# Layer 3 attention: one transposing transfer per tile for both parts of the exponentials

### Which function is being tuned?

```python
x = xn                                   # [1, 2048, 128]
q = (x @ Wq).reshape(B, N, H, Dh).transpose(0, 2, 1, 3)      # H = 16, Dh = 64
k = kv[..., :H * Dh].reshape(B, N, H, Dh).transpose(0, 2, 1, 3)
v = kv[..., H * Dh:].reshape(B, N, H, Dh).transpose(0, 2, 1, 3)
s = jnp.einsum('bhid,bhjd->bhij', q * scale, k)
gm = jax.lax.stop_gradient(jnp.max(s, axis=-1, keepdims=True))
causal_mask = jnp.triu(jnp.ones((N, N), bool), 1)
p = jnp.where(causal_mask, 0.0, jnp.exp(s - gm))
num = jnp.einsum('bhij,bhjd->bhid', p, v)
out = num / (jnp.sum(p, axis=-1, keepdims=True) + EPS)
return out.transpose(0, 2, 1, 3).reshape(B, N, H * Dh) @ Wo + bo
```

### What was edited?

The two f16 parts of a tile lie one behind the other in one buffer (`p_parts`), n blocks of the high part and then n of the low part, and one transposing DMA turns both, issued once the low part is written. The semaphores of the two transposes become one set: ScalarE's high part and GpSimd's low part wait for the same transfer of the earlier tile, and TensorE waits once per tile. The buffers have the same size in sum.

```diff
@@ -2467,8 +2467,7 @@
             qs2, kh2, kl2 = (sb(n, [P, 2, TOK], F16) for n in ("q_pair", "k_high", "k_low"))
             v2 = sb("v_pair", [P, 2, NT, VW + 1], F16)
             p32 = sb("p", [P, 2, BLOCKS, P])
-            ph, pl = sb("p_high", [P, 2, BLOCKS, P], F16), sb("p_low", [P, 2, BLOCKS, P], F16)
-            pTh, pTl = sb("pT_high", [P, 2, BLOCKS, P], F16), sb("pT_low", [P, 2, BLOCKS, P], F16)
+            parts, parts_T = (sb(n, [P, 2, 2 * BLOCKS, P], F16) for n in ("p_parts", "pT_parts"))
             tri = sb("past", [P, P])
             mx, bias = sb("half_max", [P, 2, 2]), sb("exp_bias", [P, NT])
             raw = sb("o_raw", [P, 2, NT, VW])
@@ -2478,12 +2477,12 @@
             o_pair = ps[:, OBANK, :].rearrange("p (r c) -> p r c", r=2)
             with stage(nc, "wv_loaded", "w_loaded0", "w_loaded1", "const_set", "q_raw", "k_raw", "v_raw", "q_high", "q_low", "k_highs",
-                       "p_high", "p_low", "hT0", "hT1", "hT2", "hT3", "lT0", "lT1", "lT2", "lT3",
+                       "p_high", "p_low", "pT0", "pT1", "pT2", "pT3",
...
-                    hT0, hT1, hT2, hT3, lT0, lT1, lT2, lT3, summed, o_out, den_set, den_inverted, o_summed, o_ready,
+                    pT0, pT1, pT2, pT3, summed, o_out, den_set, den_inverted, o_summed, o_ready,
...
 
                 wo = m.xn[:, 0:H * DH].rearrange("p (k n) -> p k n", n=P)
@@ -2501,15 +2500,18 @@
 
                     return o_all[:, k, PLACE0[c]:PLACE0[c] + 7:2, :, :].rearrange("p n r d -> p n (r d)")
 
-                high_turned, low_turned = (hT0, hT1, hT2, hT3), (lT0, lT1, lT2, lT3)
+                turned_parts = (pT0, pT1, pT2, pT3)
+                high_of = lambda b0, n: slice(2 * b0, 2 * b0 + n)
+                low_of = lambda b0, n: slice(2 * b0 + n, 2 * b0 + 2 * n)
+                both_of = lambda b0, n: slice(2 * b0, 2 * b0 + 2 * n)
                 turns_by = lambda p: 16 * (p // 4 + 1)
                 PER_SLOT = NT // 4
 
-                def turned_before(eng, turned, at, p):
+                def turned_before(eng, at, p):
 
                     for before in held_by(p):
                         now, _, b = shift(at, 0, before)
-                        wait(eng, turned[b % 4], now(16 * PER_SLOT, turns_by(b)))
+                        wait(eng, turned_parts[b % 4], now(16 * PER_SLOT, turns_by(b)))
 
                 @block.sync
                 def _(sp):
@@ -2518,18 +2520,12 @@
                             for r in range(2):
                                 sp.dma_start(dst[:, h % 2, r, :], src[:, ds(h * DH, DH)]).then_inc((w_loaded0, w_loaded1)[h % 2], 16)
 
-                    def turn_high(at, p):
-                        buf, b0, n = place(p)
-                        wait(sp, p_high, at(NT, p + 1))
-                        wait(sp, summed, at(PAIRS, p // 2 + 1 - 2))
-                        sp.dma_start_transpose(pTh[:, buf, b0:b0 + n, :], flat(ph[:, buf, b0:b0 + n, :]))\
-                          .then_inc(high_turned[p % 4], 16)
-
-                    def turn_low(at, p):
+                    def turn_parts(at, p):
                         buf, b0, n = place(p)
                         wait(sp, p_low, at(NT, p + 1))
-                        sp.dma_start_transpose(pTl[:, buf, b0:b0 + n, :], flat(pl[:, buf, b0:b0 + n, :]))\
-                          .then_inc(low_turned[p % 4], 16)
+                        wait(sp, summed, at(PAIRS, p // 2 + 1 - 2))
+                        sp.dma_start_transpose(parts_T[:, buf, both_of(b0, n), :], flat(parts[:, buf, both_of(b0, n), :]))\
+                          .then_inc(turned_parts[p % 4], 16)
 
                     def prologue(at):
                         sp.dma_start(wv[:], inp["L3_attn_Wkv"][:, ds(H * DH, H * DH)]).then_inc(wv_loaded, 16)
@@ -2539,8 +2535,7 @@
                     def head(at, par, h, first, last):
                         for p in range(NT):
                             if not first or p >= 1:
-                                turn_low(*shift(at, par, p - 1)[::2])
-                            turn_high(at, p)
+                                turn_parts(*shift(at, par, p - 1)[::2])
                             if p == 0 and last:
                                 sp.wait_ge(q_raw, NCH * H)
                                 sp.wait_ge(k_raw, NCH * H)
@@ -2550,7 +2545,7 @@
                                 load(h + 2)
 
                     def epilogue(at):
-                        turn_low(*shift(at, 0, -1)[::2])
+                        turn_parts(*shift(at, 0, -1)[::2])
 
                     heads_in_line(prologue, head, epilogue)
 
@@ -2578,9 +2573,9 @@
                     def low(at, p):
                         buf, b0, n = place(p)
                         wait(pool, p_high, at(NT, p + 1))
-                        turned_before(pool, low_turned, at, p)
-                        pool.tensor_tensor(flat(pl[:, buf, b0:b0 + n, :]), flat(p32[:, buf, b0:b0 + n, :]),
-                                           flat(ph[:, buf, b0:b0 + n, :]), ALU.subtract).then_inc(p_low, 1)
+                        turned_before(pool, at, p)
+                        pool.tensor_tensor(flat(parts[:, buf, low_of(b0, n), :]), flat(p32[:, buf, b0:b0 + n, :]),
+                                           flat(parts[:, buf, high_of(b0, n), :]), ALU.subtract).then_inc(p_low, 1)
 
                     def prologue(at):
                         pool.wait_ge(r.stored, 16 * EXPERTS)
@@ -2675,14 +2670,14 @@
                         mine = work[piece * len(work) // pieces:(piece + 1) * len(work) // pieces]
                         for p, part, b in mine:
                             buf, b0, n = place(p)
-                            if b == 0:
-                                wait(pe, (high_turned, low_turned)[part][p % 4], at(16 * PER_SLOT, turns_by(p)))
+                            if b == 0 and part == 0:
+                                wait(pe, turned_parts[p % 4], at(16 * PER_SLOT, turns_by(p)))
                             if (p, part, b) == work[0]:
                                 wait(pe, o_out, at(PAIRS, pair))
                                 if pair == 0:
                                     wait(pe, const_set, 3)
                                     wait(pe, v_copied, at(4, 4))
-                            mm = pe.matmul(o_pair[:, p % 2, 0:VW], (pTh, pTl)[part][:, buf, b0 + b, :], v2[:, par, b, 0:VW],
+                            mm = pe.matmul(o_pair[:, p % 2, 0:VW], parts_T[:, buf, 2 * b0 + part * n + b, :], v2[:, par, b, 0:VW],
                                            start=(part == 0 and b == 0), stop=(part == 1 and b == n - 1))
                         if piece == pieces - 1:
                             mm.then_inc(summed, 1)
@@ -2805,8 +2800,8 @@
                     def split(at, p):
                         buf, b0, n = place(p)
                         wait(act, masked, at(NT, p + 1))
-                        turned_before(act, high_turned, at, p)
-                        act.activation(flat(ph[:, buf, b0:b0 + n, :]), flat(p32[:, buf, b0:b0 + n, :]), ACT.Copy)\
+                        turned_before(act, at, p)
+                        act.activation(flat(parts[:, buf, high_of(b0, n), :]), flat(p32[:, buf, b0:b0 + n, :]), ACT.Copy)\
                            .then_inc(p_high, 1)
 
                     def out(at, par, pair):
```

### What did one profiled run look like?

How to read it: one execution, slowest core, us unless ns; L and a number is a source line. 1 busy time by engine, 2 the same in 40 slices (tenths; PEclk the granted TensorE clock), 3 DMA queues, 4 the chain that set the end, 5 groups by cost and what they waited for, 6 DMA issues and landing times. The chain is left out here.

```text
span 1989.1 us, 30683 instructions
## 1 busy us (share of the span) xinstructions
PE 1724.1 (87%) x10623; PEld 1107.6 (56%) x10623; DVE 1417.5 (71%) x2088; ACT 1201.9 (60%) x2047; POOL 1121.0 (56%) x1025
## 2 busy tenths in 40 slices
PE   6738999999878798968789998998999999999988
PEld 2416777789543476624635555555555555555564
DVE  3756777763455898753278888888888888888883
ACT  5573333346436576443378787777777777877760
POOL 2425555523200674113237888788888878888880
PEclk7668999997789999988899999999999999999999
DMA  1303222221100000004119998999998999999992
GB/s 39 84 21 94 68 82 86 83 67 32 27 14 6 8 1 1 1 23 138 48 32 158 158 157 158 161 160 161 162 161 150 156 154 161 168 164 165 160 162 54
DMA packets 632582, 193.21 MB, mean 97 GB/s; under 512 B 591617, under 2 KB 624146, under 8 KB 632414
## 3 DMA queue, kind: packets, MB, share of 16 engines
q1 hardware_dynamic: 624038, 167.69, 46.7%
q0 software_dynamic: 8224, 23.51, 3.9%
q10 hardware_dynamic: 168, 0.06, 0.0%
HBM read 36.96 MB, written 12.55 MB: 25 GB/s over the span
## 5 line engine op out<-in xcount | busy, mean ns | idle before, releaser
L2883 DVE TENSOR_REDUCE half_max<-scores 128x1 f32<-128x1024 f32 x512 | 614.6, 1218 | 134.4 <-PE scores L2665 128.6
L2582 POOL TENSOR_TENSOR p_low<-p,p_high 128x2048 f16<-128x2048 f32 (+15 forms) x256 | 576.1, 2251 | 152.7 <-ACT p_high L2809 131.4
L2665 PE MATMUL scores<-k_high,q_pair 128*128 128x512 f16 x1024 | 304.6, 379 | 67.6 <-ACT p L2794 63.0
L2794 ACT ACTIVATE p<-scores,exp_bias 128x1024 f32<-128x1024 f32 (+7 forms) x384 | 317.4, 861 | 70.7 <-DVE exp_bias L2888 68.3
L2809 ACT ACTIVATE p_high<-p 128x2048 f16<-128x2048 f32 (+15 forms) x256 | 282.6, 1104 | 40.7 <-DMA pT_high<-p_high 32.4
L2665 PE MATMUL scores<-k_low,q_pair 128*128 128x512 f16 x1024 | 304.9, 379 | 0.0
L2685 PEld LDWEIGHTS scores<-v_pair,pT_high 128*128 128x128 f16 x2176 | 150.5, 98 | 102.6 <-issue 61.3
L2685 PE MATMUL scores<-v_pair,pT_low 128*128 128x129 f16 x2176 | 185.2, 221 | 10.8 <-DMA pT_low<-p_low 10.5
L2685 PE MATMUL scores<-v_pair,pT_high 128*128 128x129 f16 x2176 | 187.1, 221 | 3.5 <-DMA pT_high<-p_high 3.4
L2685 PEld LDWEIGHTS scores<-v_pair,pT_low 128*128 128x128 f16 x2176 | 146.2, 98 | 45.9 <-DMA pT_low<-p_low 14.9
L2665 PEld LDWEIGHTS scores<-k_low,q_pair 128*128 128x128 f16 x1024 | 99.2, 97 | 122.2 <-issue 0.8
(11 more groups left out here) (503 smaller groups left out, 3207.0 us busy)
## 6 DMA issues: line engine op xcount, KB each, us to landing
pT_high<-p_high SPq DMA_TRANSPOSE x256, 3.6
pT_low<-p_low SPq DMA_TRANSPOSE x256, 3.7
slots<-zero_row SPq DMA_DIRECT2D x1, 3036.0 KB, 14.3
slot_rows<-slots SPq DMA_DIRECT2D x23, 132.0 KB, 2.3
slots_out<-expert_out SPq DMA_DIRECT2D x23, 128.0 KB, 1.8
w_up<-in_L_ffn_inter_w_dram SPq DMA_DIRECT2D x1, 2048.0 KB
x_tokens<-in_L_attn_x_dram SPq DMA_DIRECT2D x4, 256.0 KB, 3.5
dispatched<-moe_rows SPq DMA_DIRECT2D x1, 1024.0 KB, 10.9
```

What stands on the lines that cost most here:

```text
L2582: pool.tensor_tensor(flat(pl[:, buf, b0:b0 + n, :]), flat(p32[:, buf, b0:b0 + n, :]), flat(ph[:, buf, b0:b0 + n, :]), ALU.subtract).then_i ...
L2665: mm = pe.matmul(ps[:, b.start + i, :], q, k[:, par, cs(2 * half + i)], start=start, stop=not start)
L2794: act.activation(flat(p32[:, buf, b0 + first:b0 + first + w, :]), flat(ps[:, banks(p, half), :])[:, 0:w * P], ACT.Exp, bias=bias[:, p:p + ...
L2883: dve.tensor_reduce(mx[:, p % 2, half:half + 1], flat(ps[:, b[half], :]), AX.X, ALU.max, negate=True)\
```

### How fast was the old version?

| | |
|---|---|
| time, median of 3 runs | 1985.29 us (1982.64 to 1988.27) |
| profiled execution | 1990.92 us, span 1989.1 us |
| busy, share of the span | TensorE 87%, VectorE 71%, ScalarE 60%, GpSimd 56% |
| the scores' maxima (L2883, VectorE) | 614.6 us, 512 of 1218 ns |
| the low part (L2582, GpSimd) | 576.1 us, 256 of 2251 ns |
| the high part (L2809, ScalarE) | 282.6 us, 256 of 1104 ns |
| transposes `pT_high`, `pT_low` | 256 each, median 3.6 and 3.7 us from issue to landing |

### Did it help?

The kernel now needs 1.7% less time.

| | before | changed |
|---|---|---|
| time, median | 1984.28 us (4 runs, 1982.64 to 1988.27) | 1951.48 us (4 runs, 1950.11 to 1956.05) |
| span of the profiled execution | 1989.1 us | 1954.3 us |
| one head, median | 57.1 us | 54.81 us |

The ratio is 0.9832, with an interval of 0.981 to 0.9854: 33 us less. The row "one head" is worked out from the profiled execution of each kernel: the distance from the start of GpSimd's low part of tile 0 to that of the next head, median of 15. Before, the 15 distances lie between 55.4 and 58.6 us; in the changed kernel twelve of them lie between 54.80 and 54.82 us. 2.3 us in each of 16 heads are 37 us, which is the size of the whole gain.

A forecast was written before the change was run, and what follows sets the result against it. The prediction took the queue issuing the transposes as the tight part, no engine being saturated by work alone. It counted about half of 46 us of waits, 23 us, as gain from 1984.28 us: 1962 us, range 1938 to 1992 us.

The forecast's parts named there:

- the queue is late, and it is the queue that ends the waits: Layer 3 attention, second half of a head: the transpose queue runs behind its data; one issue fewer per tile clears the backlog.
- what an issue costs: Transpose queue: about 1.2 us fixed plus 0.06 us per block; a tile's pair about 3.4 us, one issue about 2.2.
- what the waits are worth: Waits for transposes, ScalarE 29.5 us and GpSimd 16.5 us: most should go, about 23 us over the stage counted as gain.
- The bound on the gain: TensorE, 92% busy in layer 3 attention, leaves 67 us in 800 us at most.
- The rival: DMA engines limited by bytes, backlog stays, tile 0 waits for both parts: about 2005 us; slower by over 0.3%: chance 0.17.
- The first half: Transposes in layer 3 attention: bytes, not issues, limit the DMA engines, so the backlog at a head's end stays.
- The second half: Split of tile 0 waits for both parts: about 2 us more twice in each of 16 heads, a third hidden.
- The prediction's worst case: Whole kernel, if bytes limit and tile 0's split waits for both parts: about 2005 us.

### Why was the prediction right, with two sizes off?

The prediction was 1962 us, 1938 to 1992 us; measured were 1951.48 us, 33 us less than before where 23 were forecast.

**The main cause.** SyncE's queue issued 32 transposes in each head of 57.1 us, and an issue holds that queue for about 1.2 us however small it is. The transposes held it for 52.2 us of a head and four loads of weights for 2.2 us; with the short gaps between issues the queue was full but for 0.3 us, its issues started up to 9 us behind their data, and ScalarE, GpSimd and TensorE waited in turn. With one transfer per tile the transposes hold the queue for 43.3 us, it has 8.2 us of room, and a head takes 54.8 us. That this is the cause was shown in both directions. With two transfers put back for every tile, all else as changed, the kernel took 2019.05 us. With half of the bytes in one transfer per tile it took 1948.85 us, and with the same half in 44 short transfers per head 2072.29 us.

**Right: the queue is late, and it is the queue that ends the waits.** The prediction read it from back-to-back issues and from tile 13's low part, whose transfer was issued 5 us behind its data. The trace bears this out: that transfer landed at 1431.14 us, and GpSimd started on tile 0, which waits for it, at 1431.30 us. Moving ScalarE's output copy, worth 15 us in the changed kernel (1936.75 us), was worth nothing measurable in the kernel before (1985.24 us, ratio 0.9995 with an interval of 0.9977 to 1.0012): as long as the queue limits, what the compute loop gains goes into longer waits for transposes.

**Mis-sized: what an issue costs.** A block is 128 x 128 f16 values, and a tile has 1 to 16 of them in each part. The prediction took 1.2 us fixed plus 0.06 us per block, from two rows, and so 3.4 us for a tile's two issues, 2.2 us for one, and a saving of 1.2 us for each tile, 19 us per head. Measured were 3.3 us, 2.7 us and 8.9 us per head. The row of 16 blocks that it read, 2.10 us, was the second shortest of the 16 low parts of that tile; their median is 3.2 us. After a pause of the queue an issue takes 1.2 us up to 8 blocks, 1.9 us for 16, 2.7 us for 18 and 4.9 us for 32, which is about 0.16 us for each block above 18; right behind other issues 16 blocks took 2.8 us. So 24 blocks took 3.65 us in one transfer against 1.46 + 1.75 us in two. Merging pays where the parts are short: the eight small tiles of a head (1 to 8 blocks) went from 22.8 to 11.6 us of queue time, the eight large ones from 29.3 to 31.7 us. With only the small tiles merged the kernel took 1951.99 us, the whole gain; with only the large ones merged 2018.1 us, 1 us from no merging at all.

**Mis-sized: what the waits are worth.** The prediction counted half of the 46 us that ScalarE and GpSimd waited for transposes in 800 us; the half was a guess, and that it came near the measured gain is partly luck. These waits fell to 2.8 us. It left out TensorE's own waits for transposes in the same 800 us, 31.6 us, which fell to 1.7 us. TensorE is the busiest engine, and by size that term alone comes near the measured 33 us; but the terms overlap, and how far was not taken apart. The bound on the gain held: 67 us of TensorE's idle time in 800 us before, 42 us after.

**The rival: bytes limit, and the shared wait costs.** The first half is false for the changed kernel: with half of the bytes turned the DMA engines' share fell from 0.97 to 0.50 and a head stayed at 54.80 us. For the kernel before no run halved the bytes at 32 issues. The second half is true as long as the queue is tight. With two late transfers and the shared wait the kernel was 34 us slower than before; the late order alone, in the old buffers, accounts for 10 us of that, and the rest comes with the one buffer and its one semaphore. The prediction's worst case had 21 us for both. As it is worded, 2 us twice in each of 16 heads with a third hidden, it gives 43 us and some 2028 us; the 2005 us go with two thirds hidden. The change can be read as a loss of 34 us and a gain of 67 us. The loss does not show once the queue has room: letting the large tiles' high parts go early again gave 1950.85 us, the same as the change, and ScalarE's wait for the shared semaphore is 2.8 us.

**Why no more than 33 us.** At some 43 us of queue time a head is 54.8 us, and it stays so at 23.2 us. The compute loop sets it, which the prediction did not name as the next limit: TensorE is busy 189 of 200 us and waits 42 us in 800 for exponentials, which stood in ScalarE's order behind a copy that itself waits for TensorE. With that copy one step later the kernel took 1936.75 us.

The Trainium skill, "DMA: Bandwidth & Descriptors", section "Rules for kernel authors", advises to coalesce many small transfers and says that under 64 KB one pays mostly overhead. The direction agrees with these runs. For the time that a transpose holds its queue the overhead reaches further: here a block is 32 KB, and an issue of 8 blocks, 256 KB, still took 1.2 us after a pause of the queue, as one of 3 blocks did.

### What carries over to other kernels?

Count the time for which a queue is held by its issues, not only the bytes: where many short transfers stand in one queue, compare the sum of the issue durations, loads and small gaps included, with the period of the loop, and look how far each issue starts behind its data. Sum real durations over whole periods: issues of the same size differ, 16 blocks here from 1.7 to 3.9 us. Merge the short transfers. Merging the long ones (9 to 16 blocks each) brought nothing here, and merging further (two tiles in one transfer, 2033.59 us) only delayed the data. When an edit that shortens the compute loop changes nothing, look at which wait grew, and try it again once that one is gone.

### What did the runs show that was not expected?

- A DMA share of 0.92 to 0.99 was no sign of a limit. It was 0.97 in a stretch of the changed kernel, where halving the bytes changed nothing, 0.98 in the fastest kernel (1936.75 us), and 0.40 in the slowest (2072.29 us), which the queue limited.
- The floor of a transposing issue: of 704 issues of 1 to 7 blocks the shortest took 1.176 us and the median 1.256 us; the quickest landing in any run came 2.2 us after the start of its issue.
- A long issue is not cheaper per block than two of half the size: 24 blocks held the queue for 3.65 us in one, and for 3.21 us in two.
- Late data cost as much as a full queue: two transfers per tile behind the low part, with one semaphore for both, held the queue no longer than the kernel before did (51.8 and 52.2 us) and took 34 us more.
- A loop that one order of instructions sets repeats almost exactly: 54.80 to 54.82 us for most heads, where the queue-limited kernel spread over 3 us.
